# Pair and triple features: small joined pairs moved behind the large ones, products moved from GpSimd to VectorE

### What is the reference?

```python
pairs, trips = _combo_idx(d)          # all combinations of 2 and of 3 of the 64 columns
pw = x[:, pairs[:, 0]] * x[:, pairs[:, 1]]
tp = x[:, trips[:, 0]] * x[:, trips[:, 1]] * x[:, trips[:, 2]]
feats = jnp.concatenate([x, pw, tp], axis=1)
h = feats @ W + b
mu = jnp.mean(h, axis=-1, keepdims=True)
var = jnp.var(h, axis=-1, keepdims=True)
hn = (h - mu) * jax.lax.rsqrt(var + LN_EPS) * gamma + beta
return jax.nn.relu(hn)
```

### What does the change do?

The three smallest joined pairs, (26, 30), (25, 29) and (24, 28), are computed after the large ones, each between two stretches of nine packs; three groups of 3 tiles that stood between small pairs move to the head. VectorE makes all products (16 tiles and 36 packs) and the chunk sums, at fixed units of its stream (`PROD_AT`, `SUMS_AT`). ScalarE's queue issues the stores of products. GpSimd keeps the memsets and the scale sums. The packs' products are made in pairs 6 to 11 of the new order, which are pairs 9 to 14 of the old.

```diff
-JOINED = [(26, 30), (25, 29), (24, 28), (20, 27), (19, 23), (18, 22), (13, 17), (12, 16), (14, 21), (11, 15),
-          (9, 10), (7, 8),
-          (6, 5), (4, 3), (2, 1), (0, -1)]
+JOINED = [(20, 27), (19, 23), (18, 22), (13, 17), (12, 16), (14, 21), (11, 15),
+          (9, 10), (7, 8), (6, 5), (4, 3), (2, 1), (0, -1)]
+
+BIG = len(JOINED)
+JOINED += [(26, 30), (25, 29), (24, 28)]
 CAP = 2 * CHUNKS
 LAST = 6
-RINGS = RAW - CHUNKS + 2
+
+RINGS = 12
+LATE_AT = {"B11": 12, "B12": 14, "B21": 16, "B22": 18}
+LATE_EXTRA = [RAW - 1]
+NORM_AT = 20
...
-BETWEEN = dict(enumerate(SMALL[5:8] + [h for h in _alone if h[1] <= CAP]))
-HEAD = SMALL[:5] + SMALL[8:] + [h for h in _alone if h[1] > CAP]
+BETWEEN = {2: h for h in _alone if h[1] <= CAP}
+HEAD = SMALL + [h for h in _alone if h[1] > CAP]
...
+STRETCH = PACKS // (len(JOINED) - BIG + 1)
...
+    if _within == STRETCH - 1 and _bank != FINAL_BANK:
+        for _m in range(BT):
+            add_drain(_u, _bank + _m, _m, ONE)
+        joined_pair(BIG + _stretch)
...
-PACK_TIME = {9 + n: range(6 * n, 6 * n + 6) for n in range(PACKS // 6)}
+PACK_TIME = {6 + n: range(6 * n, 6 * n + 6) for n in range(PACKS // 6)}
...
+PROD_AT = {2: 3, 3: 4, 4: 11, 5: 12, 6: 13, 7: 14, 8: 19, 9: 20, 10: 21, 11: 22, 12: 25, 13: 26, 14: 29, 15: 30}
+SUMS_AT = {5: 1, 10: 2, 22: 3, 28: 4, 33: 5, ALONE_END + 5: 6}
+for _q, _packs in PACK_TIME.items():
+    for _j, _k in enumerate(_packs):
+        PROD_AT[PT + _k] = PAIR_FIRST[_q] + 2 + _j * (PAIR_FIRST[_q + 1] - PAIR_FIRST[_q] - 3) // 6
+PRODS_BEFORE = {}
+for _f, _u in PROD_AT.items():
+    PRODS_BEFORE.setdefault(_u, []).append(_f)
+
+STORE_LAG = 5
...
-            for q in range(len(JOINED)):
+            for q in range(BIG):
                 for n in later_loads[q]:
                     load(n)
                 for n in PACK_TIME.get(q, ()):
                     gather(PT + n)
...
             for n in range(PACKS):
+                if n % STRETCH == STRETCH // 2 and BIG + n // STRETCH < len(JOINED):
+                    for k in later_loads[BIG + n // STRETCH]:
+                        load(k)
...
         @block.gpsimd
         def _(pool):
...
-            for q in range(len(JOINED)):
-                for k in PACK_TIME.get(q, ()):
-                    multiply(PT + k)
-                    store(PT + k)
...
         @block.scalar
         def _(act):
...
+                act.dma_start(dst, src).then_inc(p_stored[s], 16)
...
+                for f in PRODS_BEFORE.get(u - STORE_LAG, []):
+                    if f >= PT:
+                        act.wait_ge(prod_ready, prod_count(f))
+                        store(f)
...
         @block.vector
         def _(dve):
...
+            def multiply(f):
+                s = f % GATHER
+                rows = P if f < PT else rows_of_pack(f - PT)
+                if f >= PRODS:
+                    dve.wait_ge(p_stored[prod_slot(f)], 16 * p_stores(f - PRODS))
...
+                dve.wait_ge(gathered[s], GATHER_DONE[f])
+                nc.vector.tensor_tensor(prod[0:rows, prod_slot(f), :], left[0:rows, s, :], right[0:rows, s, :],
+                                        ALU.mult).then_inc(prod_ready, 1)
+
+            def sums_of(c):
+                n = S_ORDER.index(c)
...
+                nc.vector.tensor_tensor(sums[:, 0, :], a21, a22, ALU.add).then_inc(s_ready, 1)
+                nc.vector.tensor_tensor(sums[:, 2, :], a11, a21, ALU.subtract).then_inc(s_ready, 1)
...
             for u, unit in enumerate(UNITS):
+                for f in PRODS_BEFORE.get(u, []):
+                    multiply(f)
+                if u in SUMS_AT:
+                    sums_of(SUMS_AT[u])
                 for kind, n in BUILDS_BEFORE.get(u, []):
                     build_lo(kind, n)
                 if u < SELECTED:
                     build_first(u)
                 split_lo(u)
```

More of the change, by code:

```diff
@@ L266, with joined_pair @@
 PAIR_FIRST = []
-for _q, (_i, _k) in enumerate(JOINED):
+def joined_pair(_q):
+    global _regions, _t_count
+    _i, _k = JOINED[_q]
     _c = chunks_of(_q)
@@ L271 @@
     PAIR_FIRST.append(len(UNITS))
-    _shift = 3 * (_q % 2) if _c == 2 else 0
-    if _q and chunks_of(_q - 1) > 2:
+    _shift = 3 if _c == 2 else 0
+    if 0 < _q < BIG and chunks_of(_q - 1) > 2:
         _regions = {"B11": _regions["B22"], "B12": _regions["B21"], "B21": _regions["B11"], "B22": _regions["B12"]}
-    _at = {kind: base + _shift for kind, base in _regions.items()}
+    _at = {kind: base + _shift for kind, base in _regions.items()} if _q < BIG else LATE_AT
     _load = {}
@@ L278 @@
         _load[_kind] = add_load(_kind, range(_at[_kind], _at[_kind] + _c), group=_g, chunks=_c)
-    _places = [CHUNKS * (n + 1) - 1 for n in range(_extra)]
+    _places = [CHUNKS * (n + 1) - 1 for n in range(_extra)] if _q < BIG else LATE_EXTRA[:_extra]
     if _extra:
@@ L301 @@
             _last[_what] = _u
-        if _q == len(JOINED) - 1:
+        if _q == BIG - 1:
             LAST_PAIR[_what] = len(UNITS)
@@ L338 @@
         _slot_lo[_s] = _last["E"] + 1
+for _q in range(BIG):
+    joined_pair(_q)
     if _q in BETWEEN:
         _g, _lo, _hi = BETWEEN[_q]
-        _slots = [CHUNKS * n + 2 for n in range(_hi - _lo + 1)] if _lo == 1 else [RAW - 1]
-        plain_group(len(HEAD) + _q, _g, _lo, _hi, _slots, 4)
+        plain_group(len(HEAD) + _q, _g, _lo, _hi, [RAW - 1], 4)
 PAIR_END = len(UNITS)
+STRETCH = PACKS // (len(JOINED) - BIG + 1)
 FINAL_BANK = 0
-_final_banks = tuple(range(FINAL_BANK, FINAL_BANK + BT))
+PACK_UNIT = {}
 for _n in range(PACKS):
     _s = _n % RINGS
+    _stretch, _within = divmod(_n, STRETCH)
+    _bank = FINAL_BANK if _stretch == len(JOINED) - BIG else BT
+    PACK_UNIT[_n] = len(UNITS)
     _load0 = add_load(f"K{_n % 8}", [_s], pack=_n)
-    _u = add_unit("pack", _load0, _s, 1, pack=_n, banks=_final_banks, opens=_n == 0)
+    _u = add_unit("pack", _load0, _s, 1, pack=_n, banks=tuple(range(_bank, _bank + BT)), opens=_within == 0)
     _slot_lo[_s] = _u + 1
-PACK_UNIT = {n: PAIR_END + n for n in range(PACKS)}
+    if _within == STRETCH - 1 and _bank != FINAL_BANK:
+        for _m in range(BT):
+            add_drain(_u, _bank + _m, _m, ONE)
+        joined_pair(BIG + _stretch)
 N_UNITS = len(UNITS)
-FIRST_SUMS = len(DRAINS)
 PACK_COUNT = {}
@@ L377 @@
 S_ORDER = [c for c in CHUNK_ORDER if c <= CHUNKS]
-BUILDS = [("first", 1), ("first", 2), ("S", 1), ("K", 2), ("S", 2)] + [("T", PT - n) for n in range(4)]
+BUILDS = [("first", 1), ("first", 2), ("K", 2), ("S", 1), ("S", 2)] + [("T", PT - n) for n in range(4)]
 for _c in S_ORDER[2:]:
@@ L382 @@
 BUILT = {b: n + 1 for n, b in enumerate(BUILDS)}
-PACK_TIME = {9 + n: range(6 * n, 6 * n + 6) for n in range(PACKS // 6)}
[L387 to L390, removed]
+PACK_TIME = {6 + n: range(6 * n, 6 * n + 6) for n in range(PACKS // 6)}
+BUILD_AT = {("K", 2): 8, ("S", 1): 9, ("S", 2): 13,
+            ("T", PT): 17, ("T", PT - 1): 18, ("T", PT - 2): 19, ("T", PT - 3): 20,
+            ("K", 3): 24, ("S", 3): 26, ("K", 4): 27, ("S", 4): 31, ("K", 5): 32,
+            ("S", 5): ALONE_END + 3, ("K", 6): ALONE_END + 4, ("S", 6): ALONE_END + 9}
+PROD_AT = {2: 3, 3: 4, 4: 11, 5: 12, 6: 13, 7: 14, 8: 19, 9: 20, 10: 21, 11: 22, 12: 25, 13: 26, 14: 29, 15: 30}
[7 more added lines that the diff above has]
+STORE_LAG = 5
 for _n in range(TWOS):
-    BUILD_AT["two", _n] = PAIR_FIRST[-1] + 11 + 2 * _n if _n < CHUNKS // 2 else PACK_UNIT[2 * _n] - 5
+    BUILD_AT["two", _n] = PAIR_FIRST[BIG - 1] + 11 + 2 * _n if _n < CHUNKS // 2 else PACK_UNIT[2 * _n] - 5
 BUILDS_BEFORE = {}
@@ L395 @@
     BUILDS_BEFORE.setdefault(BUILD_AT[_b], []).append(_b)
-TWO_PLACES = [(c, at, used) for at, used in ((0, "P1"), (4, "P6"), (6, "P7"), (2, "P4")) for c in range(0, CHUNKS, 2)]
+TWO_PLACES = [(c, at, used) for at, used in ((0, "P1"), (4, "P6"), (6, "P7"), (2, "P4")) for c in (2, 4) if (c, at) != (2, 2)]
 def built_for(unit):
@@ L690, in _ @@
             sp.wait_ge(lo_ready, PAIR_END)
-            for dst, src in ((w_raw[:, RINGS, :], gamma), (w_raw[:, RINGS + 1, :], beta)):
+            for dst, src in ((w_raw[:, NORM_AT, :], gamma), (w_raw[:, NORM_AT + 1, :], beta)):
                 sp.dma_start(dst, src.to_broadcast([P, OUT])).then_inc(norm_in, 16)
@@ L699, in _, with ones @@
         def _(pool):
+            def ones(f):
+                n = LEAD if f < PT else D - LEAD
+                if f < PT:
+                    pool.wait_ge(first_prod, SELECTED)
+                else:
+                    pool.wait_ge(prod_ready, prod_count(f - GATHER))
+                nc.gpsimd.memset(right[0:n, f % GATHER, :], 1.0).then_inc(ones_set, 1)
+            nc.gpsimd.memset(scale[:, :, ONE:ONE + 1], 1.0).then_inc(scales_ready, 1)
+            pool.wait_ge(scales_ready, 1)
+            ones(TILE_ORDER.index(PT))
+            pool.wait_ge(x_in, 16)
+            for q, (i, k) in enumerate(JOINED):
+                i, k = (ONE if g < 0 else g for g in (i, k))
```

(51 more changed lines are left out.)

### Where does the old version spend its time?

How to read it: one execution, slowest core, us unless ns; L and a number is a source line. 1 busy time by engine, 2 the same in 40 slices (tenths; PEclk the granted TensorE clock), 3 DMA queues, 4 the chain that set the end, 5 groups by cost and what they waited for, 6 DMA issues and landing times.

```text
span 888.5 us, 10553 instructions
## 1 busy us (share of the span) xinstructions
PE 861.9 (97%) x3734; PEld 703.1 (79%) x3734; DVE 744.1 (84%) x832; ACT 321.7 (36%) x374; POOL 129.4 (15%) x149
## 2 busy tenths in 40 slices
PE   7799899999999999999999999999999999999996
PEld 4677687787888888888887878888888888888885
DVE  4788989988999988879899897998998988965426
ACT  3333233422333433333333333334333435445321
POOL 3746003000000000003140040500404100000000
PEclk9999999999999999999999999999999999999998
DMA  8885531350135141429492845828449271359701
GB/s 232 246 251 151 190 122 56 131 190 13 36 119 196 54 154 36 142 94 293 179 297 83 267 147 209 277 83 287 139 177 291 92 271 50 119 186 274 186 1 47
DMA packets 74686, 141.41 MB, mean 159 GB/s; under 512 B 9305, under 2 KB 9305, under 8 KB 74633
## 3 DMA queue, kind: packets, MB, share of 16 engines
q1 hardware_dynamic: 66889, 120.22, 42.5%
q0 software_dynamic: 4144, 13.57, 4.0%
q10 hardware_dynamic: 3600, 6.95, 2.6%
HBM read 126.09 MB, written 14.61 MB: 158 GB/s over the span
## 4 chain that ended last, share of the span: by engine, by line
PE 81%; DVE 10%; issue 4%; POOL 2%; DMA 1%; SPq 1%; ACT 0%; DVEq 0%; ACTq 0%; POOLq 0%
PE psum L959 27%; PE psum L961 27%; PE psum L960 27%; DVE acc L893 4%; DVE w_lo L866 3%; DVE w_raw L883 2%; DMA right<-x_t 1%; SPq L643 1%; PE psum L952 1%; DVE a_lo L859 0%; DMA w_raw<-sel 0%; ACT w_hi L826 0%; POOL sums L744 0%; POOL prod L731 0%; POOL scale L768 0%
## 5 line engine op out<-in xcount | busy, mean ns | idle before, releaser
L959 PE MATMUL psum<-w_hi,a_hi 128*128 128x512 f32 x1242 | 487.2, 392 | 15.2 <-DVE w_lo L866 13.4
L960 PE MATMUL psum<-w_lo,a_hi 128*128 128x512 f32 x1242 | 485.0, 391 | 0.0
L961 PE MATMUL psum<-w_hi,a_lo 128*128 128x512 f32 x1242 | 484.9, 390 | 0.0
L826 ACT CAST w_hi<-w_raw 128x1024 fp32r<-128x1024 f32 (+1 forms) x328 | 285.3, 888 | 505.4 <-DVE w_raw L883 279.2
L866 DVE TENSOR_TENSOR w_lo<-w_raw,w_hi 128x1024 fp32r<-128x1024 f32 (+1 forms) x328 | 353.1, 1093 | 52.6 <-ACT w_hi L826 51.6
L959 PEld LDWEIGHTS psum<-w_hi,a_hi 128*128 128x128 f32 x1242 | 234.2, 189 | 73.2 <-DVE w_lo L866 22.4
L961 PEld LDWEIGHTS psum<-w_hi,a_lo 128*128 128x128 f32 x1242 | 234.1, 188 | 49.0
L960 PEld LDWEIGHTS psum<-w_lo,a_hi 128*128 128x128 f32 x1242 | 234.1, 188 | 48.3
L893 DVE SCALAR_TENSOR_TENSOR acc<-psum,scale,acc 128x512 f32<-128x512 f32 x284 | 198.3, 743 | 68.6 <-PE psum L961 68.5
L883 DVE TENSOR_TENSOR w_raw<-w_raw 128x1024 f32<-128x1024 f32 (+1 forms) x136 | 167.4, 1231 | 0.9 <-DMA w_raw<-w 0.4
L731 POOL TENSOR_TENSOR prod<-left,right 128x512 f32<-128x512 f32 (+1 forms) x50 | 71.6, 1438 | 468.9 <-DMA right<-p_list 458.7
(11 more groups left out here) (34 smaller groups left out, 71.9 us busy)
## 6 DMA issues: line engine op xcount, KB each, us to landing
w_raw<-w SPq DMA_DIRECT2D x16, 1536.0 KB, 8.7
w_raw<-w SPq DMA_DIRECT2D x17, 768.0 KB, 5.8
w_raw<-w SPq DMA_DIRECT2D x12, 1024.0 KB, 6.5
w_raw<-w SPq DMA_DIRECT2D x8, 1280.0 KB, 7.0
w_raw<-w SPq DMA_DIRECT2D x18, 512.0 KB, 7.9
q_list<-prod POOLq DMA_DIRECT2D x35, 256.0 KB, 3.8
left<-q_list SPq DMA_DIRECT2D x9, 512.0 KB, 5.3
p_list<-prod POOLq DMA_DIRECT2D x16, 256.0 KB, 3.9
```

The costliest lines, as they stand in the source:

```text
L826: nc.scalar.copy(w_hi[0:rows, unit.ring:unit.ring + unit.width, :], w_raw[0:rows, unit.raw:unit.raw + unit.width, :]).then_inc(hi_ready, 1)
L959: nc.tensor.matmul(psum[:, bank, :], hi, wh, start=start, stop=False, skip_group_check=True)
L960: nc.tensor.matmul(psum[:, bank, :], hi, wl, start=False, stop=False, skip_group_check=True)
L961: return nc.tensor.matmul(psum[:, bank, :], lo, wh, start=False, stop=stop, skip_group_check=True)
```

### What were the times without the change?

| | before |
|---|---|
| time, median of 3 | 891.21 us |
| profiled execution, its time | 890.28 us |
| its span | 888.5 us |
| TensorE busy | 861.9 us (97%), 3734 matmuls |
| VectorE busy | 744.1 us (84%) |
| ScalarE busy | 321.7 us (36%) |
| GpSimd busy | 129.4 us (15%) |
| matmuls from 600 to 650 us | 222, TensorE busy 50.00 us |
| matmuls from 160 to 300 us | 610, TensorE busy 139.15 us |
| VectorE busy from 550 to 650 us, `w_lo` of two slots | 37 times, mean 1335 ns |
| the same from 160 to 300 us, GpSimd idle | 33 times, mean 1215 ns |

### Faster or slower?

New time over old: 1.0388, so slower.

The changed kernel takes 926.00 us (median of four runs, 920.92 to 928.12) where the kernel before takes 891.41 us in the same comparison: ratio 1.0388, 95% interval 1.0370 to 1.0405, so 34.6 us slower. The profiled execution of the changed kernel has a span of 925.1 us.

What follows compares the result with a forecast made beforehand. TensorE was taken to bound the kernel wherever it starts 222 matmuls in 50 us. The terms gave 891 - 6 - 4 + 1 + 26 = 908 us, stated as 905 us, 8 times in 10 between 880 and 919 us.

Steps and rivals of the forecast that it cites:

- the price of these six waits: Six pairs in which packs are multiplied: 24 us lost to standing, perhaps 2 us more for the clock, 26 us in all.
- The mechanism: Pairs multiplying packs: gathers begin only after the pair's last load of W is issued; VectorE reaches the first product before.
- The place of the third unit: Pair read in the old trace: third unit's `w_lo` made at 558.6 us, so VectorE would stand about 4.7 us.
- TensorE's share of it: Six pairs with pack products: TensorE loses 5 us in the pair read, 4 us on average, 24 us for six.
- The clock: After TensorE's gaps in the six pairs: perhaps 2 us more in all.
- The gains: Head and later residuals: 6 us back at the start and 4 us from 300 to 600 us, against 1 us for late pairs.
- The head: From 20 to 110 us: about 16 us short of full rate, of which the change gives 6 us back.
- The shorter residuals from 300 to 600 us: VectorE's residuals of two slots fall from 1335 to 1215 ns, worth 4 us of TensorE's loss there.
- The late small pairs: Small joined pairs moved late, between stretches with slack: they cost 1 us.
- The sum of 908 us: Whole kernel: 891 - 6 - 4 + 1 + 26 = 908 us, stated as 905 us because the head may give more.
- The other side: Pairs multiplying packs: VectorE's lead absorbs the wait for gathers, only gains remain, about 880 us; chance of faster 0.24.

### Why the direction was right and the size wrong

**The main cause.** VectorE was given each pair's first product of gathered rows ahead of the pair's third unit, before those rows had landed. In six pairs it stood 40.7 us in all; TensorE, which needs the residuals behind that product, stood 30.0 us and then ran about 54 matmuls at half rate. With the first product of each pair moved four units later, the other five moved by four units to none, and nothing else changed, the kernel took 884.56 us instead of 926.00, against 890.21 us for the kernel before. The same edit with the small pairs in their old place took it from 930.24 to 887.46 us. The forecast was 905 us, between 880 and 919 us; the step that failed is the price of these six waits: 24 us of standing and 2 us of slow starts were forecast, and 30 us and 11 us were measured.

**The mechanism: right.** The prediction said that the gathers begin only once the pair's last load of W is issued, and that VectorE would come to the product first. In the changed kernel it is so in all six pairs, with waits of 3.2 to 9.4 us. That the rows land late because W's loads stand ahead of them in the queue is read from the traces and wasn't tested.

**The place of the third unit: misread.** The prediction said that the third unit's residual was made at 558.6 us and that VectorE would stand 4.7 us. These are the rows of VectorE in that pair before the change:

```profile
549.33 1.82 DVE L866 TENSOR_TENSOR w_lo<-w_raw,w_hi 128x512 fp32r<-128x512 f32 x2
551.81 1.23 DVE L866 TENSOR_TENSOR w_lo<-w_raw,w_hi 128x1024 fp32r<-128x1024 f32 x1 [0.66 <-ACT w_hi L826]
...
556.13 1.22 DVE L866 TENSOR_TENSOR w_lo<-w_raw,w_hi 128x1024 fp32r<-128x1024 f32 x1
```

The first row holds two instructions in 1.82 us, the short residual that ends the pair before (0.68 us elsewhere) and this pair's first one of 1.2 us. So 551.8 is the second unit and 556.1 the third. From there to 563.26 us, when the first rows had landed and GpSimd multiplied them, are 7.1 us, against a mean of 6.8 us (40.7 / 6) measured after. This slip didn't enter the sum: TensorE's share, 5 us, was worked out from the product's start at 563.26 us and not from where the third unit had stood.

**TensorE's share of it: too small.** The prediction gave 5 us for the pair that it read and then took 4 us on average, 24 us in all. Measured were 30.0 us over the six, 5.0 us each, and 6.78 us in that very pair. There the first product started 14.6 us after the queue began with the gathers (486.2 to 500.8) instead of 12.8 us (550.5 to 563.3); these 1.8 us are the whole difference between 5 and 6.78.

**The clock: the largest miss in this term.** The prediction gave the slow starts after the gaps 2 us for all six. After the gaps of 2.84 us and of 4.79 to 7.83 us TensorE ran at a granted clock of 0.50, the lower of its two levels (1.2 of 2.4 GHz), and about 54 matmuls started 0.43 us apart instead of 0.23, 11 us. Only the pair with two gaps of 1.48 and 0.60 us shows none. The row needed was in the trace before; behind this gap of 2.10 us some eight matmuls started about 0.43 us apart:

```profile
104.72 0.50 PE L959 MATMUL psum<-w_hi,a_hi 128*128 128x512 f32 x1 [2.10 <-DVE w_lo L866]
```

But the same trace has a gap of 3.45 us, at 38.5 us, with no slow start behind it, so it gave a likely price and no rule.

The Trainium skill, "TensorE: Matmul & The Clock Gate", section "Wait — 56ns, not 53.3ns?", gives 426.7 ns from start to start at 512 columns in the cold state and 215.7 ns in the warm one; the first agrees with the 0.43 us here, while these f32 matmuls start 0.227 us apart at full clock. Waits and slow starts together are 41 us, where the prediction had 26; taking the cause away was worth 41.4 us.

**The gains: 9 us forecast, 5.7 us measured**, as the kernel with the products four units later shows (890.21 to 884.56). By its matmuls against those of before, at 0.227 us each, the terms come out so:

- The head was to give 6 us. It gave more: 64 matmuls more from 20 to 110 us in the changed kernel, though 27 are lost again from 110 to 160 us, where VectorE is 95% busy with the first joined pair, (20, 27), behind the full head. At 300 us the kernel with later products is 53 matmuls ahead (1238 against 1185), 12 us.
- The shorter residuals from 300 to 600 us were to give 4 us. VectorE's residuals of two slots did fall, from 1337 to 1218 ns in 300 to 700 us, and its additions from 1379 to 1219 ns, though the 19.5 us of busy time that the two groups have less are spent on 35 products of 684 ns, 23.9 us. TensorE gained nearly what was forecast all the same: from 300 to 600 us it started 1325 matmuls without a break, where the kernel before started 1312, 13 or 3 us.

```profile
L866 DVE TENSOR_TENSOR w_lo<-w_raw,w_hi 128x1024 fp32r<-128x1024 f32 x127 | 167.6, 1337 | 3.5 <-ACT w_hi L826 3.0
```

```profile
L889 DVE TENSOR_TENSOR w_lo<-w_raw,w_hi 128x1024 fp32r<-128x1024 f32 x129 | 155.8, 1218 | 8.5 <-ACT w_hi L819 7.6
...
L861 DVE TENSOR_TENSOR prod<-left,right 128x512 f32<-128x512 f32 x35 | 23.9, 684 | 1.2 <-DMA right<-p_list 1.2
```

```profile
300.00:600.00 300.00, 297.94 (x1312) 245.59 (x1311) 267.11 (x274) 110.36 (x120) 48.25 (x48) 1.00 0.53 171
```

```profile
300.00:600.00 300.00, 300.00 (x1325) 248.42 (x1324) 266.12 (x299) 113.71 (x121) 0.00 (x0) 1.00 0.62 200
```

The first and third fences are the kernel before, the second and fourth the one with later products; the first two hold VectorE's groups from 300 to 700 us, the last two the length of the stretch, then busy time and instructions of TensorE, its weight loads, VectorE, ScalarE and GpSimd, the granted clock, and the DMA engines' share and GB/s. The residual took a mean of 1337 ns where GpSimd was busy for 72.8 of the 400 us, and 1218 ns with GpSimd idle. The Trainium skill's page "SBUF — State Buffer", section "SBUF: two separate sides", says that a VectorE operation with two inputs in SBUF and a GpSimd operation that reads SBUF contend for a port pair that one of them holds at a time; the two means agree with it.

- The late small pairs were to cost 1 us. From 700 to 850 us, with them inside, the kernel with later products starts 634 matmuls where the kernel before starts 664, 7 us. In the changed kernel two stretches in those pairs, with the same columns, have VectorE busy without a break and TensorE short of the 45 to 46 matmuls of a full 10 us:

```profile
830.00:840.00 10.00, 8.62 (x37) 6.51 (x36) 10.00 (x13) 6.17 (x8) 0.00 (x0) 1.00 0.49 163
840.00:850.00 10.00, 9.39 (x42) 7.42 (x41) 10.00 (x14) 0.64 (x2) 0.00 (x0) 1.00 0.78 277
```

- A loss of 3 us wasn't forecast at all. At the end of the last large pair the kernel with later products starts 79 matmuls from 680 to 700 us, 13 short of full, and the changed kernel 38 from 720 to 730 us, with VectorE busy for only 6.2 us. There ScalarE stands 7.1 us for TensorE before it builds one of the packs' first factors, and VectorE's next residual stands for ScalarE; in the changed kernel:

```profile
ACT a_hi L774 <- PE psum L988: 7.1, 1, 7.1
```

```profile
723.84 1.22 DVE L889 TENSOR_TENSOR w_lo<-w_raw,w_hi 128x1024 fp32r<-128x1024 f32 x1 [4.25 <-ACT w_hi L819]
```

The change also gives those factors other places, by a line that the cut diff doesn't show (`TWO_PLACES`): the third of them now takes a place that the pair's fourth product P6 still reads, where the kernel before gave it one that is free after the first, P1. The kernel before has no such wait of ScalarE, and all five kernels with the new places have one of 7.1 us, wherever the small pairs stand. No run put the old places back, so that they are the cause is read from the program and the traces.

Added up, 12 + 3 - 7 - 3 = 5 us, close to the 5.7 us measured. The sum of 908 us was thus short by 15 us in the six pairs and by some 3 us in the gains, 926 us; the step from 908 down to 905 us, for a head that might give more, made it worse, although the head did give more. The two halves of the change also need each other. With the late products, the products on VectorE and the fuller head win 2.7 us with the small pairs in front (887.46 against 890.21), and the small pairs' new place 2.9 us more (884.56); with GpSimd still multiplying, the new place and the fuller head lose 8.1 us (898.35).

**The other side**, that the gathered rows would land in time because VectorE's lead absorbs the wait, leaving about 880 us, didn't occur. VectorE can't have such a lead here: at the start of a pair it drains what TensorE has just finished, so it is some two units ahead at most when it comes to the product. That lead took up 10.7 us of the 40.7 us, and TensorE stood for the other 30.0.

### What carries over to other kernels?

When work moves from a side engine to an engine that works in order, its waits move too. Find on the old trace when its inputs land, count the units in the new stream up to that time one by one, opening merged rows, and place the work behind it; here four units were worth 41 us, and with them the kernel was 5.7 us faster than before. Price a gap of TensorE with the slow start that may follow it: here 30 us of gaps brought 11 us more. When the parts of a change are added up, go through the whole diff: the new places of the packs' first factors had no price in the sum, and 3 us were lost beside them.

### What did the runs show of the hardware that was not expected?

- A short gap of TensorE can cost a slow start of 1.5 to 2.8 us. In the changed kernel a gap of 2.84 us was followed by 8 matmul starts at 0.43 us, and gaps of 4.79 to 7.83 us by 10 to 13. With the small pairs in front and the products at the third unit a gap of 2.44 us was followed by 8, and gaps of 3.99 to 6.34 us by only 7 to 9; in the kernel before one of 2.10 us was followed by 8. None came after 1.48 us and 2.08 us in the changed kernel and after 3.45 us in the kernel before. So the gap's length alone doesn't decide it; what does, these runs don't show.
- VectorE multiplies 128 x 512 f32 from SBUF in 0.68 us. GpSimd took a mean of 1.44 us for the same products, and from 300 to 700 us, where it made 36 of them, VectorE's residual of two slots took a mean of 1.34 us instead of 1.22. Over that stretch VectorE was busy 357.4 us before and 352.4 us with the products added (the kernel with later products).
